# B and C loaded as plain 1 MB pieces through the ring, w_out's forms in the piece's own buffer, and two sum buffers in the matmul groups

**Profiler page.** How to read it: one execution, slowest core, us unless ns; L and a number is a source line. 1 busy time by engine, 2 the same in 40 slices (tenths; PEclk the granted TensorE clock), 3 DMA queues, 4 the chain that set the end, 5 groups by cost and what they waited for, 6 DMA issues and landing times.

```text
span 3212.6 us, 38513 instructions; the slowest of 8 cores (3199.7 to 3212.6 us)
## 1 busy us (share of the span) xinstructions
PE 2610.3 (81%) x12108; PEld 1233.9 (38%) x12116; DVE 2051.8 (64%) x2921; ACT 1314.5 (41%) x1206; POOL 841.0 (26%) x779
## 2 busy tenths in 40 slices
PE   0344543369999999999888899889859999999996
PEld 0233332224444444443333333333324444444442
DVE  1455556566676676678888888888858817547111
ACT  4255565655444444445555555555400020300203
POOL 2111111014334334344444444444410000000000
PEclk9766766679999999999999999999979999999998
DMA  9588778876555555547777777777667687786753
GB/s 292 138 276 286 262 262 286 294 265 238 204 188 198 202 186 200 202 147 205 200 198 209 207 209 201 202 205 211 167 198 219 204 261 231 213 259 195 219 154 131
DMA packets 181272, 692.72 MB, mean 216 GB/s; under 512 B 16208, under 2 KB 77904, under 8 KB 123472
## 3 DMA queue, kind: packets, MB, share of 16 engines
q1 hardware_dynamic: 88560, 522.46, 46.9%
q0 software_dynamic: 92512, 167.80, 21.2%
HBM read 597.92 MB, written 96.47 MB: 216 GB/s over the span
## 4 chain that ended last, share of the span: by engine, by line
PE 55%; DVE 17%; DMA 11%; issue 7%; ACT 5%; POOL 2%; another core or an unknown queue 1%; DVEq 1%; ACTq 0%; SPq 0%; POOLq 0%
PE ps L1252 30%; PE ps L1303 19%; DMA RNG<-wgv 4%; DMA w2sp<-E 4%; DMA RNG<-w2sp 2%; PE ps L1157 2%; ACT E L1056 2%; PE ps L1171 2%; PE ps L1124 2%; DVE RNG L697 1%; DVE RNG L836 1%; DVE E L661 1%; DMA RNG<-hsp 1%; POOL E L389 1%
## 5 line engine op out<-in xcount | busy, mean ns | idle before, releaser
L1252 PE MATMUL ps<-AFR,E 128*128 128x512 f16 x7168 | 1567.7, 380 | 96.0 <-ACT E L1070 76.4
L1252 PEld LDWEIGHTS ps<-AFR,E 128*128 128x128 f16 x7168 | 695.5, 98 | 966.5 <-issue 145.9
L1303 PE MATMUL ps<-RNG,AFR 128*128 128x512 fp8e4 x3584 | 790.0, 383 | 60.3 <-DVE AFR L841 44.0
L1303 PEld LDWEIGHTS ps<-RNG,AFR 128*128 128x128 f16 x3584 | 351.9, 99 | 497.6 <-issue 87.8
L380 POOL TENSOR_TENSOR E<-E 128x512 f32<-128x512 f32 x128 | 181.0, 1414 | 682.7 <-DVE E L792 682.7
L969 ACT ACTIVATE RNG<-RNG 128x2048 f32<-128x2048 f32 x124 | 235.8, 1902 | 150.4 <-DMA RNG<-wgv 150.3
L1091 ACT ACTIVATE E<-E 128x2048 f32<-128x2048 f32 x16 | 30.6, 1910 | 627.1 <-DVE E L878 626.4
L1045 ACT ACTIVATE RNG<-RNG,cols 128x2048 f32<-128x2048 f32 x128 | 266.9, 2085 | 2.5 <-DMA RNG<-wgv 2.5
L1171 PE MATMUL ps<-c_id,AFR 128*128 128x128 f32 x256 | 62.1, 424 | 219.3 <-ACT AFR L1034 183.4
L386 POOL TENSOR_TENSOR E<-E 128x512 bf16<-128x512 f32 x128 | 163.0, 1274 | 150.8 <-ACT E L1080 150.8
L759 DVE TENSOR_TENSOR E<-E,ps 128x512 f32<-128x512 f32 x128 | 88.0, 688 | 167.9 <-PE ps L1252 91.0
(11 more groups left out here) (192 smaller groups left out, 2714.7 us busy)
## 6 DMA issues: line engine op xcount, KB each, us to landing
RNG<-wgv SPq DMA_DIRECT2D x256, 1024.0 KB, 8.3
RNG<-wo SPq DMA_DIRECT2D x128, 1024.0 KB, 6.4
RNG<-w2sp SPq DMA_DIRECT2D x224, 512.0 KB, 4.0
hsp<-E POOLq DMA_DIRECT2D x128, 256.0 KB, 2.7
RNG<-hsp POOLq DMA_DIRECT2D x64, 512.0 KB, 5.3
w2sp<-E POOLq DMA_DIRECT2D x64, 256.0 KB, 3.7
E<-x2sp POOLq DMA_DIRECT2D x8, 2048.0 KB, 14.3
out<-E POOLq DMA_DIRECT2D x8, 2048.0 KB, 12.4
```

Source lines behind the costliest of these rows:

```text
L1252: ins = t.matmul(bank((5 * n + bk) % 8), f[:, fw * 1024 + a * 128:fw * 1024 + (a + 1) * 128], aslot(p, sa)[:, a * 512:(a + 1) * 512], star ...
L1303: ins = t.matmul(bank(hb + 2 * tt + ds), op[:, kt * 256 + tt * 128:kt * 256 + (tt + 1) * 128], WR[n % 4][:, jj * 1024 + ds * 512:jj * 1024 ...
```

**Timings so far.**

- median of 3 executions: 3218.95 us (3214.56 to 3421.13)
- the profiled execution: 3214.12 us, span 3212.6 us
- spans of the 8 cores: 3199.7 to 3212.6 us, granted clock 0.923 to 0.926
- busy: PE 2610.3 us (81%), DVE 2051.8 (64%), ACT 1314.5 (41%), POOL 841.0 (26%)
- DMA: 692.72 MB, mean 216 GB/s
- L1252 PE, matmuls of stage 2: 7168 of them, 380 ns each, 1567.7 us
- L389 POOL, C12 x G1: 128 of them, 1273 ns each
- L1056 ACT, ring buffer to Q: 64 of them, 2002 ns each
- first matmul of stage 2 (L1252): 671.14 us from the start

**Reference program.**

```python
# linear recurrence with 256 complex states
Bu = x @ (gamma * B).T                        # B_re, B_im: [256, 2048]
H  = scan(h_t = A * h_{t-1} + Bu_t)           # complex
x  = layernorm(x + Re(H @ C.T) + D * x)       # C_re, C_im: [2048, 256]

# gated feed-forward part, weights rounded to -1, 0, 1 and activations to integers up to 127
def bitlinear(x, w):
    s = mean(abs(w));  w = clip(round(w / s), -1, 1) * s
    a = 127 / max(abs(x), axis=-1);  return round(x * a) / a @ w.T
h = rmsnorm(x)
value, gate = split(bitlinear(h, w_gv))       # w_gv: [16384, 2048]
x = layernorm(x + x + bitlinear(value * silu(gate), w_out))  # w_out: [2048, 8192]
```

**Modification.** B and C are laid out on the host as four pieces each of 128 x 2048 f32. They go through the ring ahead of, and after, the first four w_gv pieces, and VectorE casts them into BB (before its other work) and into CB (between the first chunk's two rotations). The chunks take 14 sums each instead of 13, after 8 instead of 10 at the start; that leaves a tail of 8 pieces instead of 14, four of them on VectorE as before. In stage 2, ScalarE writes the rounded w_out values as fp16 into the first half of the piece's own ring buffer, VectorE makes all seven forms there, and one DMA stores them; buffer Q and its semaphores are gone. Its room is used for a second RU, so that even and odd groups have one each. The parts left out below only remove semaphores and waits of Q's stores.

```diff
@@ -21,7 +21,7 @@
 DT = D // 128
 UNITS = OH // 128
 CH = 8
-HEAD, EACH = 10, 13
+HEAD, EACH = 8, 14
 EPS = 1e-5
 QB = 127.0
 MAGIC = 12582912.0
@@ -68,7 +68,8 @@
     return [2 * v, 2 * v + 1] if 0 <= v < NO // 2 else []
 
 
-RING = [("s", n) for n in range(NW)] + [("w", 0), ("w", 1)]
+RING = ([("b", n) for n in range(4)] + [("s", n) for n in range(4)] + [("c", n) for n in range(4)]
+        + [("s", n) for n in range(4, NW)] + [("w", 0), ("w", 1)])
 for _u in range(UNITS):
     _it = [("o", i) for i in sum_items(_u)] + [("q", i) for i in quant_items(_u)]
     _w = [("w", 2 * _u + 2), ("w", 2 * _u + 3)] if _u + 1 < UNITS else []
@@ -79,7 +80,7 @@
 
 def on_act(n):
 
-    return n < 116 or n % 3 != 2
+    return n < 120 or n % 2 != 1
 
 
 def acts_upto(n):
@@ -93,10 +94,8 @@
         return nc.dram_tensor(name, shape, F32, kind="ExternalInput").ap()
 
     x_h = ext("x", [T, D])
-    BreT_h = ext("BreT", [D, NS])
-    BimT_h = ext("BimT", [D, NS])
-    CreT_h = ext("CreT", [NS, D])
-    CimT_h = ext("CimT", [NS, D])
+    bt_h = ext("bt", [4, 128, 2048])
+    ct_h = ext("ct", [4, 128, 2048])
     nul_h = ext("nul", [128, 2])
     thl_h = ext("thl", [128, 2])
     Dv_h = ext("Dv", [128, D])
@@ -160,11 +159,11 @@
     DIAG = E[:, 4096:6144]
 
     DQREP = E[:, 7168:9216]
-    RU, U3, C22, C21, C12, G1 = (E[:, 9216 + i * 512:9216 + (i + 1) * 512] for i in range(6))
+    RU = [E[:, 14336:14848], E[:, 9216:9728]]
+    _, U3, C22, C21, C12, G1 = (E[:, 9216 + i * 512:9216 + (i + 1) * 512] for i in range(6))
     HB = E[:, 12288:12800].bitcast(BF16)
     HAB = E[:, 12800:13312].bitcast(BF16)
     PK = E[:, 13312:14336].bitcast(BF16)
-    Q = E[:, 14336:15360].bitcast(FP16)
 
     WR = [RNG[:, i * 1024:(i + 1) * 1024].bitcast(FP8) for i in range(4)]
     HL = [RNG[:, 4096 + i * 1024:4096 + (i + 1) * 1024].bitcast(BF16) for i in range(2)]
...
@@ -263,6 +262,10 @@
                 eng.wait_ge(s_abD, i + 1 - acts_upto(i))
             elif kind == "w":
                 eng.wait_ge(s_wq, i + 1)
+            elif kind == "b":
+                eng.wait_ge(s_b, i + 1)
+            elif kind == "c":
+                eng.wait_ge(s_c, i + 1)
             elif kind == "o":
                 eng.wait_ge(s_osum, i + 1)
             else:
@@ -281,20 +284,18 @@
                 s.dma_start(out=c_thl, in_=thl_h[:]).then_inc(s_thl, 16)
                 s.dma_start(out=IOTA, in_=iota_h[:]).then_inc(s_iota, 16)
                 for n, (kind, i) in enumerate(RING):
-                    if n == 4:
+                    if n == 8:
                         s.dma_start(out=DREP, in_=Dv_h[:]).then_inc(s_drep, 16)
                         s.dma_start(out=NWREP, in_=nw_h[:]).then_inc(s_nrep, 16)
                         s.dma_start(out=c_idb[:], in_=idb_h[:]).then_inc(s_idb, 16)
                     if n >= NR:
                         ring_done(s, RING[n - NR])
-                    src = wgv_h[i] if kind in ("s", "w") else wo_h[i]
+                    src = {"s": wgv_h, "w": wgv_h, "b": bt_h, "c": ct_h}.get(kind, wo_h)[i]
                     s.dma_start(out=ring(n), in_=src).then_inc(s_ring[n % NR], 16)
 
                 s.wait_ge(s_wq, 2 * UNITS)
                 s.wait_ge(s_ost[0], 16 * NO // 2)
                 s.wait_ge(s_ost[1], 16 * NO // 2)
-                s.wait_ge(s_oqs[0], 16 * NO // 2)
-                s.wait_ge(s_oqs[1], 16 * NO // 2)
                 n = 0
                 for q in range(4):
                     for f in (B11, T4, B21, T2, T3, T1, B22):
@@ -310,18 +311,9 @@
             def _(g):
                 for i in range(2):
                     g.dma_start(out=X[i], in_=x_t[i]).then_inc(s_x[i], 16)
-                for i, src in enumerate((BreT_h, BimT_h)):
-                    g.dma_start(out=BB.rearrange("p (a n) -> p a n", a=DT)[:, :, i * 256:(i + 1) * 256],
-                                in_=src.rearrange("(a p) n -> p a n", p=128)).then_inc(s_b[i], 16)
                 g.memset(c_one[:], 1.0).then_inc(s_one, 1)
                 for i in range(2, 4):
                     g.dma_start(out=X[i], in_=x_t[i]).then_inc(s_x[i], 16)
-                for nh in range(2):
-                    for im, src in enumerate((CreT_h, CimT_h)):
-                        k = nh * 2 + im
-                        g.dma_start(out=CB[:, k * 2048:(k + 1) * 2048],
-                                    in_=src[nh * 128:(nh + 1) * 128, :]).then_inc(s_c[k], 16)
-
                 def skip(c):
                     for tt in range(2):
                         i = 2 * c + tt
@@ -361,9 +353,7 @@
                     jp, ds = i // 2, i % 2
                     dst = w2sp.rearrange("f p j d -> p f j d")[:, :, jp, ds * 512:(ds + 1) * 512]
                     g.wait_ge(s_ot, 4 * i + 4)
-                    g.dma_start(out=dst[:, 0:4], in_=Q.rearrange("p (f d) -> p f d", f=4)).then_inc(s_oqs[i % 2], 16)
-                    g.dma_start(out=dst[:, 4:7],
-                                in_=rb[:, 0:1536].rearrange("p (f d) -> p f d", f=3)).then_inc(s_ost[i % 2], 16)
+                    g.dma_start(out=dst, in_=rb[:, 0:3584].rearrange("p (f d) -> p f d", f=7)).then_inc(s_ost[i % 2], 16)
 
                 g.wait_ge(s_dqr, 4)
                 for u in range(UNITS):
...
@@ -443,6 +431,8 @@
                 v.memset(c_mag_p, MAGIC).then_inc(s_mgc, 1)
                 v.memset(c_mag_n, -MAGIC).then_inc(s_mgc, 1)
                 v.memset(c_eps, EPS).then_inc(s_mgc, 1)
+                for i in range(4):
+                    v.tensor_copy(BB[:, i * 2048:(i + 1) * 2048], ring_ready(v, ("b", i))).then_inc(s_b, 1)
                 v.wait_ge(s_pa, 2)
                 own.step(v.tensor_scalar(c_p2, c_p2, 1.0, None, OP.add))
                 own.settle()
@@ -556,6 +546,8 @@
 
                 columns(0)
                 rotate_in(0)
+                for i in range(4):
+                    v.tensor_copy(CB[:, i * 2048:(i + 1) * 2048], ring_ready(v, ("c", i))).then_inc(s_c, 1)
                 rotate_out(0)
                 for c in range(CH):
                     if c + 1 < CH:
@@ -687,10 +679,9 @@
 
                 def out_weights(i):
                     rb = ring(PLACE[("q", i)]).bitcast(FP16)
-                    t1, t2, t4 = (rb[:, k * 512:(k + 1) * 512] for k in range(3))
-                    b11, b12, b21, b22 = (Q[:, k * 512:(k + 1) * 512] for k in range(4))
+                    b11, b12, b21, b22, t1, t2, t4 = (rb[:, k * 512:(k + 1) * 512] for k in range(7))
                     v.wait_ge(s_oq2, i + 1)
-                    v.tensor_scalar(Q, Q, 1.0, -1.0, OP.min, OP.max).then_inc(s_ocl, 1)
+                    v.tensor_scalar(rb[:, 0:2048], rb[:, 0:2048], 1.0, -1.0, OP.min, OP.max).then_inc(s_ocl, 1)
                     v.wait_ge(s_ocl, i + 1)
                     v.tensor_tensor(t1, b12, b11, OP.subtract).then_inc(s_ot, 1)
                     v.wait_ge(s_ot, 4 * i + 1)
...
@@ -756,14 +745,14 @@
 
                     v.wait_ge(s_pe, 7 * n + 2)
                     v.wait_ge(s_r1, n + 1)
-                    v.tensor_tensor(RU, RU, bk(1), OP.add).then_inc(s_u2, 1)
+                    v.tensor_tensor(RU[n % 2], RU[n % 2], bk(1), OP.add).then_inc(s_u2, 1)
                     if n:
                         magnitude(n - 1)
                     v.wait_ge(s_pe, 7 * n + 3)
                     v.wait_ge(s_u2, n + 1)
                     if n:
                         v.wait_ge(s_c21, n)
-                    v.tensor_tensor(U3, RU, bk(2), OP.add).then_inc(s_u3, 1)
+                    v.tensor_tensor(U3, RU[n % 2], bk(2), OP.add).then_inc(s_u3, 1)
                     if n:
                         peak(n - 1)
                     v.wait_ge(s_pe, 7 * n + 4)
@@ -798,7 +787,7 @@
                     if u == UNITS - 1 and p:
                         scale_rows(0)
                     v.wait_ge(s_pe, 7 * n + 7)
-                    v.tensor_tensor(C12, RU, bk(3), OP.add).then_inc(s_c12, 1)
+                    v.tensor_tensor(C12, RU[n % 2], bk(3), OP.add).then_inc(s_c12, 1)
 
                 signs(0)
                 floor(0)
@@ -999,7 +988,7 @@
                 a_.wait_ge(s_mgc, 3)
                 for c in range(CH):
                     mine = range(HEAD + EACH * c, HEAD + EACH * (c + 1))
-                    for n in mine[0:3]:
+                    for n in mine[0:4]:
                         absum(n)
                     for tt in range(2):
                         i = 2 * c + tt
@@ -1010,30 +999,30 @@
                         else:
                             a_.wait_ge(s_trig, 4)
                         a_.activation(V[tt], X[i % 4], AF.Square, accum_out=c_zz[:, tt:tt + 1]).then_inc(s_sq, 1)
-                        absum(mine[3 + tt])
+                        absum(mine[4 + tt])
                     a_.wait_ge(s_var, 2 * c + 1)
                     if c:
                         a_.wait_ge(s_x2, 2 * c)
                     a_.activation(c_rs, c_var, AF.Sqrt, bias=c_eps).then_inc(s_rt, 1)
-                    absum(mine[5])
+                    absum(mine[6])
```

(42 more changed lines are left out.)

**Forecast.** It took B to bound the start, and the chain of VectorE's C12 and ScalarE's copy plus the store's wait to bound stage 2's w_out units. 3219 - 28 - 64 = 3127 us; predicted 3125, range 3090 to 3165.

**Effect.** New time over old: 0.9734, so faster.

| | before | after |
|---|---|---|
| executions | 3214.56, 3217.56, 3218.95 us | 3130.75, 3132.04 us |
| the profiled execution, span | 3212.6 us | 3130.5 us |
| spans of the 8 cores | 3199.7 to 3212.6 us | 3112.2 to 3130.5 us |
| ratio | | 0.9734, 95% interval 0.9715 to 0.9754 |

A forecast was written before the change was run, and what follows sets the result against it.

The forecast's parts named there:

- 28 and 64 us: Gains forecast for stage 1 (28 us) and for stage 2's 32 units with w_out quantization (2.0 us each, 64 us).
- The step that failed: Stage 2, units quantizing w_out: TensorE's 67.6 us of waits for ScalarE's copy of product 1 into the one RU go.
- the new wait for GpSimd: Stage 2: VectorE's magnitude step, freed of the copy's wait, will wait for GpSimd's product, about 1 us a group.
- VectorE as the next limit: Stage 2, units quantizing w_out: VectorE needs 23.3 us of work a unit plus new waits, so a unit takes 25.4 us.
- The start: Stage 1: TensorE's first recurrence product, bound only by B, moves from 91.05 to near 62 us; 26 us gained after C's casts.
- The 14th sum: Stage 1 chunks: one more sum should fit ScalarE's idle time ahead of the squares, but may lengthen chunks; 5 us lost in all.
- The tail: End of stage 1: six pieces fewer, but VectorE's own chain of sums, about 33 us, ends last; some 7 us gained.

**Why the prediction was right, and where a step of it was not.**

The prediction was 3125 us, with 3090 to 3165 as its range; the kernel took 3130.75 and 3132.04 us, from 3218 (ratio 0.9734, 0.9715 to 0.9754). Between the profiled spans of the slowest cores (3212.6 and 3130.5) lie 82 us, between the medians of the cores (3208.0 and 3118.8) 89. The second stage is 62 us shorter and begins 24 us earlier; the last stage is as long as it was (881.5 and 882.3 us, medians of the cores), and the 3 us left over come from adding medians. The slowest core takes back the difference between 89 and 82: it was 5 us above the median before and is 12 above it now. The forecast had 28 and 64 us, 92 in all, so its sum came out well, with some luck in its terms, as said below.

**The main cause: ScalarE no longer waits for a store before it writes the rounded w_out values.** Without the second RU this alone gives 58 of the 62 us (stage 2 of 1595.7 us against 1653.5). Before, ScalarE had to leave the separate buffer alone until the piece before was stored (113.0 us of waits over 55 groups), and VectorE, which takes its instructions in order, then stood 1.67 us a unit for it (45.1 us, 27 times), ahead of C12, the last sum of a group, for which the next group's copy waits. With that one wait put back into the changed kernel, all else kept and both RUs in place (the store was also split in two again), stage 2 took 1656.4 us, as before the change (1653.5), and not 1591.5. What the second issue of a store costs by itself was not tried; VectorE's wait for GpSimd, which issues the stores, was no longer with it (1.1 us a time, and 1.2 in the changed kernel).

The Trainium skill, "TensorE: Matmul & The Clock Gate", section "Architectural detail: the array is 16× 32×32, not 1× 128×128", has ScalarE and VectorE as strictly first in, first out. By that rule whatever stands behind a waiting instruction waits with it, and the traces agree: in the kernel before, C12 began 4.4 to 7.9 us after the last matmul of its product (groups 70 to 119), behind the w_out steps, and VectorE's waits fell from 3.6 to 2.5 us a unit.

**The step that failed: that the second RU is part of the gain.** The prediction took TensorE's 67.6 us of waits for ScalarE's copy of product 1 as a cost that the second buffer takes away. With one RU again the kernel was just as fast (ratio 0.9722, 0.9696 to 0.9748; stage 2 1595.7 us instead of 1591.5). The wait for the copy is real, 0.8 us a group on VectorE, but right behind it VectorE's magnitude step, which takes the absolute values of GpSimd's products, needs the product of the same C12, and that takes longer. Take the copy's wait away, and the magnitude step waits 1.2 us instead of 0.4. Only with the magnitude and peak steps moved behind C22 does the second RU pay: stage 2 takes 1572.4 us with two and 1629.1 with one. But the moved steps cost 33 us with one RU, so against one RU in the old order (1595.7) the two together give 23 us. The prediction had seen the new wait for GpSimd, at about 1 us a group, and so put the unit at 25.4 us; the trace has 25.6. The new wait was in the sum, while the share of each buffer was not told apart. That the sum came out is in part luck: it had 23.3 us of VectorE's work and 2 us of waits; measured are 22.4 us of work, 2.5 us of waits and 0.7 us in pauses of under 0.15 us each. (Its 402 matmuls in 100 us would make a unit of 27.9 us before, not 27.5; from C12 to C12 it was 27.6.)

**VectorE as the next limit: right.** TensorE waits once a unit, 1.2 us, for VectorE's C22. Moving the magnitude and peak steps behind C22 took this away (TensorE then waits 0.2 us a unit for anything) and made stage 2 19 us shorter. A unit takes 24.8 us then, of which VectorE is busy 23.1; what keeps it above the 24.1 of the units without w_out was not looked into.

**The start: right in place, but the term was 10 us too large.** The prediction had the first product of the recurrence near 62 us, against 91.05 before, less a few us for VectorE's casts of C in the first chunk: 26 us gained. By the cores' medians the product came at 65.2 us instead of 89.5, 24 us earlier, and the first chunk behind it took 7 us longer (80.4 us to its rounding of V, 73.1 before), so its end is only 16 us earlier. The casts of C are 4.63 us on VectorE. And the ring stands still while C's pieces lie in it: on core 7 SyncE issued the next w_gv piece at 83.65 us, ScalarE waited 37.49 us for it, took eight sums from 89.97 us on, and came to its square at 115.02, 5.6 us after the row sums were ready. No run tells these two apart.

**The 14th sum: priced too high.** The prediction had 5 us lost over the chunks. From the end of the first chunk to that of the last it is 446.4 us with 14 sums and was 445.6 with 13 before. With 13 sums in the changed kernel (one execution) it was 449.6, and the second stage began at 661 us instead of 645.9. The sum goes where ScalarE waited for VectorE anyway: 8.4 to 12.1 us a chunk with 13 sums, of which 5.5 to 8.6 are left with 14. These 5 us make up for half of what the start fell short of.

**The tail: right.** 7.8 us gained, 7 forecast. From the last rounding of V to stage 2 it is 53.3 us on every core: the end is VectorE's own chain, and the total now follows its last difference at once.

**What to carry to other kernels.**

Ask of each wait what stands right behind it in the same engine's order, and when that would be ready: here the wait for the copy stood in front of one that ended later, and taking it away gave 4 us of stage 2 as long as the later one was there, and 57 us once that was gone. A buffer that ties an engine to a store costs where another engine, in order, needs what is written; here using the piece's own ring buffer gave 58 us and took no room. And take a small difference between stages from all cores: one core's 452 us against 445 looked like a cost that the medians (446.4 and 445.6) do not have.

**What the runs showed of the hardware.**

A running instruction of GpSimd can hold VectorE up. Two subtractions of the same shape and an addition that reads PSUM, in the changed kernel, with GpSimd's multiplications (timeline):

```profile
1804.55 1.30 DVE L686 TENSOR_TENSOR RNG<-RNG 128x512 f16<-128x512 f16 x1
1805.96 0.42 DVE L688 TENSOR_TENSOR RNG<-RNG 128x512 f16<-128x512 f16 x1
...
1806.97 0.68 DVE L790 TENSOR_TENSOR E<-E,ps 128x512 f32<-128x512 f32 x1
...
1804.00 1.57 POOL L370 TENSOR_TENSOR E<-E 128x512 f32<-128x512 f32 x1 [3.26 <-DVE E L781]
1806.62 1.58 POOL L376 TENSOR_TENSOR E<-E 128x512 bf16<-128x512 f32 x1 [1.05 <-ACT E L1067]
```

The first takes 1.30 us, the second 0.42. The first ends 0.28 us after GpSimd's multiplication (1805.57 us), and so it is, by the median, for all 53 of them between 1550 and 2240 us. The Trainium skill, "SBUF — State Buffer", section "Terms", says that the two engines share a pair of ports that one holds for its whole instruction while the other is blocked; the rows of these fp16 subtractions fit that, and VectorE's busy time thus holds some waiting. The addition from PSUM is not held up: it takes 0.68 us in the middle of GpSimd's multiplication, as it does when GpSimd is idle. In the kernel with the magnitude and peak steps moved, the same work took VectorE 0.7 us a unit more; the instructions that grew work from SBUF to SBUF, and the additions from PSUM took as long as before to within 0.01 us. Whether this blocking is the cause was not tried.

A store of all seven forms landed 5.7 us after its issue (median), one of four forms 3.7 before. The plain pieces of B landed in 23.6 us (median) with the x tiles beside them, where the second cast load of B had taken 86.8 from its issue, behind the x tiles and the first cast load; what the cast, the short rows and the place in the queue each cost was not tried.
